# Two layers of attention on one core: a new order of TensorE's work in the first layer

**Profile.** How to read it: one execution, slowest core, us unless ns; L and a number is a source line. 1 busy time by engine, 2 the same in 40 slices (tenths; PEclk the granted TensorE clock), 3 DMA queues, 4 the chain that set the end, 5 groups by cost and what they waited for, 6 DMA issues and landing times.

```text
span 598.0 us, 14579 instructions
## 1 busy us (share of the span) xinstructions
PE 562.7 (94%) x6022; PEld 441.5 (74%) x6022; DVE 419.5 (70%) x1045; ACT 259.9 (43%) x511; POOL 241.7 (40%) x278
## 2 busy tenths in 40 slices
PE   6789989999999999999999999999999999999797
PEld 3577777877887877677677787787787877887576
DVE  7778898898797787558466667576475666574664
ACT  2354436355553553332644444535436335424342
POOL 5375437234170533255352552533334425516000
PEclk9889999999999999999999999999999999999999
DMA  8340622000000000000000001001010010010012
GB/s 306 108 152 2 185 104 73 1 12 10 1 11 2 1 2 1 2 1 1 3 2 1 2 2 32 2 2 32 2 33 1 1 34 1 1 32 2 2 33 63
DMA packets 10605, 18.81 MB, mean 31 GB/s; under 512 B 1902, under 2 KB 7966, under 8 KB 10541
## 3 DMA queue, kind: packets, MB, share of 16 engines
q1 hardware_dynamic: 9819, 17.80, 8.8%
q0 software_dynamic: 672, 0.05, 0.2%
q10 hardware_dynamic: 50, 0.04, 0.0%
HBM read 12.94 MB, written 3.74 MB: 28 GB/s over the span
## 4 chain that ended last, share of the span: by engine, by line
PE 82%; DVE 12%; ACT 3%; DMA 1%; issue 1%; SPq 0%; POOL 0%; DVEq 0%
PE psA L540 38%; PE psS L596 14%; PE psO L675 9%; PE psO L540 8%; PE psN L686 4%; DVE mtop L973 3%; PE psN L696 2%; PE psS L614 2%; DVE probs L965 2%; PE psA L550 2%; PE psA L630 1%; ACT q_full L820 1%; DMA hid<-z 1%; DVE ctxt L1032 1%; DMA wraw<-in_w_proj 1%
## 5 line engine op out<-in xcount | busy, mean ns | idle before, releaser
L1252 POOL TENSOR_SCALAR q_half<-q_full,parity 128x456 f32<-128x456 f32 x62 | 88.9, 1444 | 102.5 <-ACT q_full L820 90.2
L973 DVE TENSOR_REDUCE mtop<-psS 114x8 f32<-114x912 f32 x64 | 67.9, 1102 | 10.9 <-PE psS L596 10.7
L965 DVE TENSOR_TENSOR probs<-psS,mask 114x912 f32<-114x912 f32 x64 | 67.7, 1099 | 8.3 <-PE psS L596 8.2
L854 ACT ACTIVATE avT<-psO 128x456 f32<-128x456 f32 x64 | 35.2, 551 | 70.7 <-PE psO L675 70.7
L840 ACT ACTIVATE probs<-psS 114x912 f32<-114x912 f32 x64 | 56.1, 929 | 21.1 <-PE psS L596 21.1
L596 PE MATMUL psS<-q_half,k_full 32*114 32x228 f32 x1024 | 64.2, 361 | 0.3 <-DVE k_full L958 0.3
L675 PE MATMUL psO<-probs,v_ext 114*32 114x114 f32 x2048 | 63.2, 264 | 0.0
L1252 POOL TENSOR_SCALAR k_half<-k_full,parity 128x456 f32<-128x456 f32 x32 | 45.2, 1423 | 41.3 <-ACT k_full L820 41.3
L675 PEld LDWEIGHTS psO<-probs,v_ext 114*32 114x32 f32 x2048 | 47.5, 109 | 16.1 <-issue 12.8
L596 PEld LDWEIGHTS psS<-q_half,k_full 32*114 32x114 f32 x1024 | 46.2, 172 | 6.0 <-issue 2.9
L1244 POOL TENSOR_TENSOR rstd<-ve,nhalf 114x4 f32<-114x4 f32 x16 | 16.7, 1045 | 80.7 <-DVE mneg L952 70.4
(11 more groups left out here) (258 smaller groups left out, 1402.3 us busy)
## 6 DMA issues: line engine op xcount, KB each, us to landing
xin<-in_xin SPq DMA_DIRECT2D x9, 896.0 KB, 5.9
out<-hid SPq DMA_DIRECT2D x7, 308.0 KB
hid<-z SPq DMA_DIRECT2D x9, 128.0 KB, 2.7
out<-hid SPq DMA_DIRECT2D x7, 144.0 KB
wraw<-in_w_proj SPq DMA_DIRECT2D x2, 384.0 KB, 3.6
rows<-in_rows SPq DMA_DIRECT2D x1, 512.0 KB, 6.3
gath<-in_coeff,idx POOLq DMA_INDIRECT x20, 3.5
out<-hid SPq DMA_DIRECT2D x4, 77.0 KB
```

The lines of the kernel that those rows point to most:

```text
L854: nc.scalar.activation(avT[:].rearrange("p g t -> p (g t)"), psO[:, 0:GT], ACT.Copy).then_inc(avT_ready.sem, 1)
L965: nc.vector.tensor_tensor(of_pair(probs[s % 2], p), pair(p), mask[:].unsqueeze(1).unsqueeze(1).broadcast_to([T, 2, SLOTS, T]), ALU.mult).t ...
L973: nc.vector.tensor_reduce(mtop[s][:, 2 * p:2 * p + 2], pair(p), AX.X, ALU.max).then_inc(max_done.sem, 1)
L1252: ins = nc.gpsimd.tensor_scalar(half[tensor][g % 2][:, cc, par], full[tensor][g % 2][:, cc], parity[:, par:par + 1], None, ALU.mult)
```

**Timings so far.**

- time, median of 3: 600.74 us (599.97 to 600.87)
- profiled execution: 600.27 us, span 598.0 us
- TensorE matmul (PE) busy: 562.7 us (94%)
- VectorE (DVE) busy: 419.5 us (70%)
- ScalarE (ACT) busy: 259.9 us (43%)
- GpSimd (POOL) busy: 241.7 us (40%)
- chain that ended last: PE 82%, DVE 12%, ACT 3%

**Computes.**

```
x = layernorm(h)
q, k = elu(x @ wq) + 1, elu(x @ wk) + 1 ; v = x @ wv
per head, at each token t:  S_t = sum_{u<=t} k_u v_u^T ;  z_t = sum_{u<=t} k_u
ctx_t = q_t S_t / (q_t . z_t + 1e-6)
h = h + ctx @ wo
```

**Modification.** In the lists of TensorE and ScalarE, blocks 1 and 2 of a linear step run both parts of q, and both of k, directly behind AV; TN and OUT follow them. TC of samples 0 and 1 moves to the next block, behind AV there. The lists of VectorE and GpSimd stay.

```diff
 LINEAR_ORDER = dict(
     pe=(
-        ("S", 0, 1), ("AV", 0, 0), ("QK", 1, 0), ("TN", 0, 0), ("OUT", -1, 3), ("QK", 1, 1), ("TC", 0, 0),
+        ("S", 0, 1), ("AV", 0, 0), ("QK", 1, 0), ("QK", 1, 1), ("TN", 0, 0), ("OUT", -1, 3),
         ("ET", 3),
-        ("S", 0, 2), ("AV", 0, 1), ("QK", 1, 2), ("TN", 0, 1), ("OUT", 0, 0), ("QK", 1, 3), ("TC", 0, 1),
+        ("S", 0, 2), ("AV", 0, 1), ("TC", 0, 0), ("QK", 1, 2), ("QK", 1, 3), ("TN", 0, 1), ("OUT", 0, 0),
         ("EX", 3, 0),
-        ("S", 0, 3), ("AV", 0, 2), ("V", 1, 0), ("TN", 0, 2), ("OUT", 0, 1), ("EX", 3, 1), ("XT", 2), ("TC", 0, 2),
+        ("S", 0, 3), ("AV", 0, 2), ("TC", 0, 1), ("V", 1, 0), ("TN", 0, 2), ("OUT", 0, 1), ("EX", 3, 1), ("XT", 2), ("TC", 0, 2),
         ("S", 1, 0), ("AV", 0, 3), ("V", 1, 1), ("TN", 0, 3), ("OUT", 0, 2), ("EP", 5), ("TC", 0, 3),
     ),
     act=(
-        ("AV", 0, 0), ("QK", 1, 0), ("QK", 1, 1), ("TC", 0, 0), ("ET", 3),
-        ("AV", 0, 1), ("LNX", 2), ("QK", 1, 2), ("QK", 1, 3), ("TC", 0, 1), ("EX", 3, 0),
-        ("AV", 0, 2), ("V", 1, 0), ("EX", 3, 1), ("XT", 2), ("TC", 0, 2),
+        ("AV", 0, 0), ("QK", 1, 0), ("QK", 1, 1), ("ET", 3),
+        ("AV", 0, 1), ("TC", 0, 0), ("LNX", 2), ("QK", 1, 2), ("QK", 1, 3), ("EX", 3, 0),
+        ("AV", 0, 2), ("TC", 0, 1), ("V", 1, 0), ("EX", 3, 1), ("XT", 2), ("TC", 0, 2),
         ("AV", 0, 3), ("V", 1, 1), ("TE", 4), ("TC", 0, 3),
     ),
```

**After the run.** New time over old: 0.9954, so close to no change.

The kernel after takes 597.62 us (597.27 to 597.80), the kernel before 600.34 us (599.80 to 600.87) in the same session: a ratio of 0.9954, with a 95% interval from 0.9939 to 0.9968, so 2.7 us (0.46%) faster. The span of the profiled execution fell from 598.0 to 595.5 us; the granted TensorE clock over it was 0.991 (0.989 before), and 1.00 in the linear steps of both.

A forecast was written before the change was run, and what follows sets the result against it. The prediction took TensorE, almost without gaps in the linear layer, to bound the second layer too. Waits won, 1.7 and 0.5 us (2.2), less 0.8 us for new gaps gave 1.4 us: 599.3 us, range 597.5 to 601.2.

The forecast's parts named there:

- Only the waits can be won: On TensorE: a new order only returns waits (about 3.7 us) or makes new ones; QK in a row saves nothing while streaming.
- The first step: 1.7 us: Step behind the preamble: waits for avT and ctxt go; next scores start at about 89.65 instead of 91.35 us, 1.7 us won.
- ET's wait for relu: 0.5 us: ET's single 0.5 us wait for relu should go, as TN and OUT now lie in between.
- The charge of 0.8 us for new gaps: EX behind OUT may wait for relu, some 0.2 us in four steps, plus small gaps where S follows OUT: about 0.8 us.
- The way to slower: AV of the next sample waits for the sum into hid, 0.4 us late in ten blocks: 603 us; chance of slower 0.12.

**Why the prediction was right in direction, and too small.**

**The main cause.** 2.2 of the 2.7 us come from two of the five steps, the first and the third (steps 1 and 3), in which the transposes of the text coefficients (ET) stand at the end of the first block. With the new lists in these two steps alone the kernel took 598.22 us, 0.9962 of the time before; with the new lists in the other three alone it took 600.06 us (0.9998). In the third step ET waited for ScalarE's relu of the part of q that TensorE had just made. In the first step two chains ended almost together at ET: one over VectorE's 2.1 us of mask products, its quotient (ctxt) and the transposes TC that wait for it; the other over ScalarE's copy avT, for which TN waited 1.5 us, then TN, OUT, the second part of q and its relu. Neither half of the change is worth this alone. The two parts of q and of k in a row, with TC left where it was, took 603.09 us (2.3 us more over the five steps): ET no longer waited for relu in the third step (its first block took 6.97 instead of 7.35 us), but TC then stands directly behind OUT and waits for ctxt in both blocks of each step (block 1 of step 4 took 6.44 instead of 6.08 us). TC moved alone took 600.08 us (0.5 us less over the five steps), since ET now waited 0.75 us for relu in each of the two steps. Together they save 2.73 us.

**Only the waits can be won.** The prediction had it that a new order can only give back the listed waits, and that parts of q in a row save nothing where TensorE already streams. The first did not hold: the three steps without ET, for which the list has no wait of TensorE, became 0.51 us shorter (a part of it, in steps 2 and 4, was a wait that the list leaves out, as shown below). The second held in sum: in these steps the full change and TC moved alone agree within 0.02 us a step, because what the row saves it also costs (at the charge for new gaps below). The Trainium skill ("Perfetto Trace Analysis", Optimization Strategies) says to optimize the engines that block the path when the matmul engine is idle waiting for them; here no engine was made faster, and a new order on TensorE and ScalarE alone ended a wait on the path (that of ET for relu in the third step, 0.72 us).

**The first step: 1.7 us.** Right in size. It was argued that the next scores could not start before VectorE's mask products free their bank. They started at 89.96 us, 7.96 us behind the scores ahead of them instead of 9.58: 1.62 us won, of which blocks 2 and 3 gave back 0.22, mostly because TC of sample 1 now lies in block 3. The reasons given were looser than the number: the 1.5 us wait for avT, the longest in the list, was not on the chain of waits of the kernel before, which ran over the mask products, ctxt, TC and ET. It came onto the chain only with TC moved, in series with the wait of ET; either of them could then be removed to the same end. With TC moved and ET a block later, so that ET did not wait, the first block took 7.95 us though TN still waited 1.5 us for avT. With TC moved and VectorE's text coefficients made earlier, so that TN did not wait, the first block took 7.71 us though ET still waited 0.76 us (0.23 us of this gain were lost in the block ahead, where VectorE did that work).

**ET's wait for relu: 0.5 us.** Undersized. The third step became 0.82 us shorter, its first block 0.94. The timeline of the kernel before shows why the list of waits gave too little there (start us, us, engine, line, work, count, idle before):

```profile
144.50 0.49 PE L783 MATMUL psA<-ident,cparts 128*15 128x128 f32 x3
145.54 0.39 PE L783 MATMUL psA<-ident,cparts 128*15 128x128 f32 x2 [0.55 <-ACT relu L827]
145.86 1.04 PE L596 MATMUL psS<-q_half,k_full 32*114 32x228 f32 x16
```

From the start of ET to the scores passed 1.36 us; after the change it is 0.64 (142.95 to 143.59 us), so the wait cost 0.72 us. The list counts idle time from the modelled end of the last matmul (0.49 us for three), which overlaps the next when there is no wait.

**The charge of 0.8 us for new gaps.** This is the step that failed, and it has the wrong sign. Text products (EX) that wait for relu, and gaps where scores follow OUT, were charged at 0.8 us in all, while the three steps without ET (2, 4 and 5) became 0.51 us shorter. EX did not wait: in step 4 it started 0.95 us behind the start of OUT (175.19 to 176.14 us), no later than in the block where it followed OUT before (182.71 to 183.67 us), and the relu that frees its bank had ended at 175.77 us, 0.37 us ahead of it. The gaps did come, and larger than charged: the next work starts 0.67 us behind the start of OUT where a part of q or k follows, and 0.95 to 0.96 us where scores or EX follow (0.87 with ET). Summed over the ten blocks that is 2.7 us. The forecast left out what pays for them. A second part of q or k directly behind the first lets the next work start after 1.24 us (167.48 to 168.72 us after); behind OUT it took 1.44 us ahead of TC, and 1.52 ahead of the scores with TC moved alone. So the row gives back 0.28 us there and loses 0.28 behind OUT. And TC was taken as free to move. Ahead of the scores it took 0.29 us until the next work started; behind AV and ahead of QK it takes 0.19 (172.00 to 172.19 us after). Step 4 of the kernel before:

```profile
170.07 1.03 PE L540 MATMUL psO<-lw_o,ctxT 128*114 128x256 f32 x4
...
170.74 0.56 PE L540 MATMUL psA<-xnT_low,lw_q_upper 128*128 128x456 f32 x1
...
172.18 0.36 PE L696 MATMUL psN<-ident,ctxt 114*128 114x114 f32 x2
...
172.47 1.04 PE L596 MATMUL psS<-q_half,k_full 32*114 32x228 f32 x16
...
178.35 0.20 PEld L696 LDWEIGHTS psN<-ident,ctxt 114*128 114x128 f32 x2 [0.32 <-DVE ctxt L1032]
```

Block 1 loses a TC: 0.29 us for it and 0.20 for the second part of q are won, 0.29 behind OUT lost, 0.20 in sum. Block 3 gains a TC and is 0.13 to 0.18 us longer. Block 2 swaps one TC for another and is 0.04 to 0.20 us shorter in the three steps without ET. The larger gains there are those of steps 2 and 4 (0.11 and 0.20 us), in which TC of block 2 was held back by ctxt before. The list of TensorE's matmul waits does not show this, but the weight load (PEld) of these transposes does: it waited 0.23 us for ctxt in step 2 and 0.32 in step 4 (the last line above), and in block 2 of the other steps not at all.

**The way to slower** was that AV would wait for the sum into hid, with only the scores between it and OUT, by 0.4 us in ten blocks. It came in one block of the ten, and cost 0.09 us. In step 4 the sum ended at 170.64 us, and AV started at 171.09, 0.45 us of room; VectorE does that sum ahead of joining exp and relu, so QK's earlier end does not push it back. In block 2 of the first step the sum, which stands behind the late mask products, ended only at 90.97 us, and AV started 1.06 us behind the scores instead of 0.97. Its weight load shows the wait, 0.39 us idle ahead of it where in the other blocks it is 0.30:

```profile
91.02 0.74 PEld L675 LDWEIGHTS psO<-probs,v_ext 114*32 114x32 f32 x32 [0.39 <-DVE hid L1065]
```

In sum: 1.7 and 0.5 us won less 0.8 made the forecast of 1.4 us; measured are 1.40 and 0.82 us won in the two steps with ET, and 0.51 more in the others. The time, 597.62 us, lies only 0.12 us inside the range that was given (597.5 to 601.2).

**What to carry to other kernels.**

When an engine that works through a fixed list shows hardly any waits, look for the few steps that differ from the rest (the first one behind a preamble, those with extra work) and follow the chain of waits there; the longest wait in the list may not be on it. Two moves can each be useless or harmful alone and pay together, if each takes one of two chains off the same instruction: here the row needed the later TC, and the later TC needed the row. A move of work in a list also changes what each neighbour costs, without any wait in the list: count it on both sides (here 0.28 us lost behind OUT and 0.28 us won behind the first part of q). Where the trace is as repeatable as here (0.03 us a block), the distance between two starts of the same instruction measures a change of 0.2 us that the device times cannot show.

**What was not expected of the hardware.**

The list of waits understates a wait on TensorE: 0.55 us listed were 0.72 us between starts, because matmul ends are modelled and overlap the next. The same two transposes TC hold TensorE for 0.29 us ahead of the scores and for 0.19 us ahead of QK, and OUT for 0.67 us ahead of QK and 0.96 us ahead of the scores, from start to start. A wait of a weight load for ctxt (0.32 us) need not appear among the waits of the matmuls, though the transposes behind it start late.
